# Eight gathers ahead, shared chunks inside attention, and GpSimd forming eight units' products in a gated cross-attention and expert block

## The diff under test

Gathers get eight row buffers in place of four. GpSimd no longer sums nine units: for eight units ScalarE copies the bank into SBUF (`conv_out`), GpSimd multiplies that copy by the query rows (`mul_unit`), and VectorE sums all 32 units. VectorE takes three of GpSimd's products of context rows, two of the four normalised query samples and one of the two transposed query copies of the first half; GpSimd takes the counting of the first half's choices, ScalarE copies the logits and the first ranks out of their banks. The first half's ranks and `place(0)` go behind the last unit; `sh_gu(0)` and `sh_mul(0)` go inside attention, `sh_gu(1)` to `sh_gu(3)` ahead of the second half's `rows_T`. The first load of the convolution matrices is cut in two, and `prepare_T(0)` goes ahead of `unit(0)`.

```diff
-    RX, RY = 4, 4
+    RX, RY = 8, 4
...
+        rank_sb = sb("rank_sb", [P, QB, E])
...
-            prod = early("prod", [P, 3, HD, NC, HD])
+            prod = early("prod", [P, 4, HD, NC, HD])
+            conv = early("conv", [P, 2, NE * NC])
...
-        on_pool = (8, 11, 14, 17, 20, 23, 25, 27, 29)
+        on_pool = (8, 11, 14, 16, 19, 22, 25, 28)
...
-            sp.dma_start(toep[:, 0:QH], ker[:, 0:QH]).then_inc(in_toep[0], 16)
+            sp.dma_start(toep[:, 0:2], ker[:, 0:2]).then_inc(in_toep[0], 16)
+            sp.dma_start(toep[:, 2:QH], ker[:, 2:QH]).then_inc(in_toep[1], 16)
...
-            def sum_unit(v):
-                pool.wait_ge(unit_read, v + 1)
+            def mul_unit(v):
+
+                n = by_pool(v)
+                pool.wait_ge(conv_ready, n + 1)
+                if n:
+                    pool.wait_ge(oT_shared, n)
                 g, h = divmod(v, UNITS)
-                p = prod[:, v % 3]
-                nc.gpsimd.tensor_tensor(p[:, :, :, 0:4], p[:, :, :, 0:4], p[:, :, :, 4:8], ALU.add).then_inc(halved, 1)
-                pool.wait_ge(halved, 2 * by_pool(v) + 1)
-                nc.gpsimd.tensor_tensor(p[:, :, :, 0:2], p[:, :, :, 0:2], p[:, :, :, 2:4], ALU.add).then_inc(halved, 1)
-                pool.wait_ge(halved, 2 * by_pool(v) + 2)
-                nc.gpsimd.tensor_tensor(oT[:, g, :, h * HD:(h + 1) * HD].rearrange("p n j -> p j n"), p[:, :, :, 0],
-                                        p[:, :, :, 1], ALU.add).then_inc(oT_shared, 1)
+                if g == 0:
+                    pool.wait_ge(t_out, 1)
+                    pool.wait_ge(t_out_dve, 1)
+                else:
+                    pool.wait_ge(t_out, 1 + NB)
+                q = qT[:, g, h * HD:(h + 1) * HD]
+                o = conv[:, n % 2].rearrange("p (i j n) -> p i j n", j=LO, n=NC)
+                to = prod[:, 3]
+                for n in range(2):
+                    nc.gpsimd.tensor_tensor(to[:, 0:LO, :, n * LO:(n + 1) * LO].rearrange("p j n i -> p j i n"), o[:, n * LO:(n + 1) * LO],
+                                            q[:, n * LO:(n + 1) * LO].unsqueeze(1).broadcast_to((P, LO, LO, NC)),
+                                            ALU.mult).then_inc(conv_read, 1)
+                nc.gpsimd.tensor_tensor(to[:, LO:HD].rearrange("p j n i -> p j i n"), o[:, LO:].rearrange("p i j n -> p j i n"),
+                                        q.unsqueeze(1).broadcast_to((P, LO, HD, NC)), ALU.mult).then_inc(conv_read, 1)
...
+            def count_choices(g):
+
+                bs = slice(QB * g, QB * (g + 1))
+                two = halves(g)
+                pool.wait_ge(onehot_ready, g + 1)
+                nc.gpsimd.tensor_tensor(two, onehot[:, :, 0:2], onehot[:, :, 2:4], ALU.add).then_inc(paired, 1)
+                pool.wait_ge(paired, 1)
+                with nc.allow_low_precision(reason="counts of at most one"):
+                    nc.gpsimd.tensor_tensor(chosen[:, bs], two[:, :, 0], two[:, :, 1], ALU.add).then_inc(chosen_ready, 1)
...
             add_skip(0)
-            for hc in range(1, HC):
+            add_skip(1)
+            add_skip(2)
+            for hc in range(2, HC):
                 pairs(0, hc, (0, 1, 2))
-                add_skip(hc)
-            pool.wait_ge(skip_added, HC)
+                add_skip(hc + 1)
+            pool.wait_ge(skip_added, HC + 1)
             pairs(1, 0, (0, 1, 2))
-            sum_unit(8)
+            mul_unit(8)
             pairs(1, 1, (0, 1))
-            sum_unit(11)
+            mul_unit(11)
             pairs(1, 1, (2,))
             pairs(1, 2, (0,))
-            sum_unit(14)
+            mul_unit(14)
             pairs(1, 2, (1, 2))
-            sum_unit(17)
-            pairs(1, 3, (0, 1))
-            sum_unit(20)
-            pairs(1, 3, (2,))
+            mul_unit(16)
+            pairs(1, 3, (0, 1, 2))
+            mul_unit(19)
             low_part(0)
-            sum_unit(23)
             low_part(1)
-            sum_unit(25)
+            mul_unit(22)
             low_part(2)
-            sum_unit(27)
             low_part(3)
-            sum_unit(29)
+            mul_unit(25)
+            count_choices(0)
+            mul_unit(28)
             scale_rows(0)
...
-                for b in range(QB * g, QB * (g + 1)):
+                for b in range(QB * g, QB * g + (GB if g == 0 else QB)):
...
+            def conv_out(v):
+                n = by_pool(v)
+                act.wait_ge(unit_done, v + 1)
+                if n >= 2:
+                    act.wait_ge(conv_read, 3 * (n - 1))
+                A(conv[:, n % 2], unit_bank(v)[:, 0:NE * NC], ACT.Copy).then_inc(conv_ready, 1)
...
+            def logits_out(g):
+                act.wait_ge(logits_done, g + 1)
+                A(arg[:, QB * g:QB * (g + 1), 0:NR], B_LOG[:, 0:QB * 64].rearrange("p (b n) -> p b n", b=QB)[:, :, 0:NR],
+                  ACT.Copy).then_inc(log_copied, 1)
+
+            def ranks_out():
+                act.wait_ge(rank_done, 1)
+                A(rank_sb[:], B_RANK[:, 0:QB * 64].rearrange("p (b n) -> p b n", b=QB)[:, :, 0:E], ACT.Copy).then_inc(rank_copied, 1)
...
             roots(0)
             rows(0)
+            conv_out(22)
+            conv_out(25)
             rows_T_out(0, 0)
             rows_T_out(0, 1)
             stage(0)
+            logits_out(0)
+            conv_out(28)
             base(0)
             choice_numbers(0)
+            ranks_out()
+            sh_silu(0)
+            sh_silu(1)
+            A(primed[:, 1:2], primed[:, 0:1], ACT.Sqrt)
             roots(1)
             rows(1)
             rows_T_out(1, 0)
             rows_T_out(1, 1)
-            sh_silu(0)
-            sh_silu(1)
+            sh_silu(2)
+            logits_out(1)
+            sh_silu(3)
             choice_numbers(1)
+            act.wait_ge(log_copied, 2)
             A(half_tanh[:], arg[:, :, E], ACT.Tanh, scale=0.5).then_inc(half_ready, 1)
-            sh_silu(2)
             base(1)
-            sh_silu(3)
             sh_silu(4)
             sh_silu(5)
...
             def unit_sum(v):
+                g, h = divmod(v, UNITS)
                 if v in on_pool:
-                    return
-                g, h = divmod(v, UNITS)
-                dve.wait_ge(unit_read, v + 1)
-                V.tensor_reduce(oT[:, g, :, h * HD:(h + 1) * HD].rearrange("p n j -> p j n"),
-                                prod[:, v % 3], AX.X, ALU.add).then_inc(oT_ready, 1)
+                    dve.wait_ge(conv_read, 3 * (by_pool(v) + 1))
+                    p, done = prod[:, 3], oT_shared
+                else:
+                    dve.wait_ge(unit_read, by_dve(v + 1))
+                    p, done = prod[:, by_dve(v) % 3], oT_ready
+                V.tensor_reduce(oT[:, g, :, h * HD:(h + 1) * HD].rearrange("p n j -> p j n"), p, AX.X, ALU.add).then_inc(done, 1)
...
             def choose(g):
-                dve.wait_ge(logits_done, g + 1)
-                if g:
-                    dve.wait_ge(tok_hot_ready, g)
-                    dve.wait_ge(k_hot_ready, TOPK * g)
                 qs = slice(QB * g, QB * (g + 1))
-                log = B_LOG[:, 0:QB * 64].rearrange("p (b n) -> p b n", b=QB)
+                dve.wait_ge(log_copied, g + 1)
+                log = arg[:, qs]
                 for j in range(QB):
                     step(V.max(top[:, QB * g + j], log[:, j, 0:E]))
-                step(V.tensor_copy(arg[:, qs, 0:NR], log[:, :, 0:NR]))
                 settle()
                 for j in range(QB):
                     step(V.max_index(topi[:, QB * g + j], top[:, QB * g + j], log[:, j, 0:E]))
                 settle()
-                step(V.tensor_tensor(onehot[:], expert_no[:].unsqueeze(1).unsqueeze(1).broadcast_to((P, QB, TOPK, E)),
-                                     topi[:, qs, 0:TOPK].unsqueeze(3).broadcast_to((P, QB, TOPK, E)), ALU.is_equal))
-                settle()
-                with nc.allow_low_precision(reason="counts of at most one"):
-                    V.tensor_reduce(chosen[:, qs], onehot[:].rearrange("p b k e -> p b e k"), AX.X, ALU.add).then_inc(chosen_ready, 1)
+                if g:
+                    dve.wait_ge(tok_hot_ready, 1)
+                    dve.wait_ge(k_hot_ready, TOPK)
+                V.tensor_tensor(onehot[:], expert_no[:].unsqueeze(1).unsqueeze(1).broadcast_to((P, QB, TOPK, E)),
+                                topi[:, qs, 0:TOPK].unsqueeze(3).broadcast_to((P, QB, TOPK, E)), ALU.is_equal).then_inc(onehot_ready, 1)
+                if g:
+                    two = halves(1)
+                    dve.wait_ge(onehot_ready, 2)
+                    step(V.tensor_tensor(two, onehot[:, :, 0:2], onehot[:, :, 2:4], ALU.add))
+                    settle()
+                    with nc.allow_low_precision(reason="counts of at most one"):
+                        V.tensor_tensor(chosen[:, qs], two[:, :, 0], two[:, :, 1], ALU.add).then_inc(chosen_ready, 1)
...
             def place(g):
-                dve.wait_ge(rank_done, g + 1)
```

(169 more changed lines are left out.)

14 lines of the change are left out of this document (7 added, 7 removed).

## What the kernel has to compute

```python
def xattn(k, v, q, ssm_kernel, D, head_dim):            # k = v = ctx, q = layernorm(x)
    kv = jnp.einsum('bhil,bhjl->bijhl', k_, v_)          # 16 heads of 8 rows, L = 256
    y = causal_convolution(kv, ssm_kernel)               # by FFT in the reference
    out = y + kv * D[None, None, None, :, None]
    return jnp.einsum('bijhl,bhil->bjhl', out, q_)

def ffn(inp, ...):                                       # 1024 tokens of width 256
    x = w_norm * inp * rsqrt(mean(inp * inp) + EPS)
    probs = softmax(x @ w_router)                        # 32 experts
    w_topk, sel = top_k(probs, 4)
    # rank of each choice in its expert, at most CAP = 128 slots
    y = einsum(silu(buf @ w_gate) * (buf @ w_up), w_down)   # F = 176, each expert
    out = scatter_add(w_topk * y)
    sh = silu(x @ sw_gate) * (x @ sw_up) @ sw_down       # FS = 704
    return inp + out + sigmoid(x @ w_shared_gate) * sh

x = x + tanh(g_xattn) * xattn(ctx, ctx, layernorm(x), ...)   # x is 8 x 128 x 256
x = x + tanh(g_ffn) * ffn(layernorm(x), ...)
```

## Baseline

| | before |
|---|---|
| median of 3 runs, us | 249.23 (248.54 to 255.82) |
| profiled execution, us | 248.18 |
| its span, us | 246.0 |
| mean granted TensorE clock | 0.924 of full speed |
| busy PE / DVE / ACT / POOL, us | 197.6 / 127.0 / 79.8 / 123.6 |
| chain that ended last | PE 48%, DVE 18%, DMA 18%, POOL 6%, issue 6%, ACT 3% |

### One profiled run, no edit

One profiled execution on the slowest core, in us unless ns is written; L12 is line 12 of the kernel. 1 busy time (PEld: TensorE's weight loads), 2 busy tenths in 40 slices (PEclk: granted clock), 3 DMA queues, 4 the chain that ended last, 5 costly groups with the idle time before them and its releaser, 6 DMA issues.

```text
span 246.0 us, 3011 instructions
## 1 busy us (share of the span) xinstructions
PE 197.6 (80%) x900; PEld 148.6 (60%) x900; DVE 127.0 (52%) x347; ACT 79.8 (32%) x187; POOL 123.6 (50%) x143
## 2 busy tenths in 40 slices
PE   0295888659708689999996969878888999899992
PEld 0172555437507477787774747666666777688871
DVE  2459999997995628521433221313131323135885
ACT  2934360035300371501343322424332444361100
POOL 3599699567448041420357373757574774410000
PEclk9999999967955957999998897999999999999997
DMA  6999993000059970110239495888883322139902
GB/s 143 360 391 344 334 385 141 4 1 0 1 171 306 287 264 24 31 57 0 64 104 308 135 296 188 236 282 239 275 246 103 107 89 70 52 120 354 312 15 85
DMA packets 21119, 42.59 MB, mean 173 GB/s; under 512 B 3062, under 2 KB 14267, under 8 KB 21104
## 3 DMA queue, kind: packets, MB, share of 16 engines
q1 hardware_dynamic: 17456, 34.05, 42.9%
q0 software_dynamic: 3072, 8.08, 10.4%
q10 hardware_dynamic: 576, 0.27, 0.5%
HBM read 32.22 MB, written 10.49 MB: 174 GB/s over the span
## 4 chain that ended last, share of the span: by engine, by line
PE 48%; DVE 18%; DMA 18%; POOL 6%; issue 6%; ACT 3%; SPq 0%; DVEq 0%; POOLq 0%
DMA toep<-z_scratch,row_of 15%; PE bank L915 12%; PE bank L991 9%; PE bank L928 8%; PE bank L1012 6%; DVE prod L568 3%; DMA toep<-in_L_xattn_ssm_kernel 3%; PE bank L839 3%; POOL kv L249 3%; DVE prod L570 3%; PE bank L979 2%; PE bank L870 2%; DVE oT L578 2%; POOL y_scratch L325 2%; DVE slot_hot L648 1%
## 5 line engine op out<-in xcount | busy, mean ns | idle before, releaser
L325 POOL DMA_INDIRECT y_scratch<-toep,row_to x32 | 32.6, 1018 | 31.0 <-ACT toep L462 23.7
L839 PE MATMUL bank<-kv,toep 128*128 128x384 f32 x64 | 29.5, 545 | 21.5 <-POOL toep L276 11.6
L320 POOL DMA_INDIRECT toep<-z_scratch,row_of x32 | 31.3, 977 | 25.3 <-PE bank L979 12.8
L709 DVE TENSOR_TENSOR act_u<-act_g,bank 128x176 f32<-128x176 f32 x32 | 10.8, 337 | 54.2 <-ACT act_g L456 54.2
L991 PE MATMUL bank<-wgu,xeT 128*128 128x352 f32 x80 | 28.2, 476 | 0.0
L915 PE MATMUL bank<-xs_hi,sgu_hi 128*128 128x512 f32 (+1 forms) x48 | 21.5, 448 | 7.1 <-DVE xs_lo L687 7.1
L839 PEld LDWEIGHTS bank<-kv,toep 128*128 128x128 f32 x64 | 10.6, 200 | 25.8 <-issue 24.5
L249 POOL TENSOR_TENSOR kv<-ctxT 128x512 f32<-128x512 f32 x21 | 25.4, 1233 | 0.1
L928 PE MATMUL bank<-sdn,sa 128*128 128x256 f32 (+1 forms) x96 | 24.7, 404 | 0.0
L568 DVE TENSOR_TENSOR prod<-bank,qT 128x128 f32<-128x128 f32 x64 | 19.7, 386 | 5.7 <-ACT qT L396 5.7
L696 DVE TENSOR_TENSOR sa<-kv,bank 128x512 f32<-128x512 f32 (+1 forms) x12 | 8.1, 685 | 27.0 <-PE bank L915 13.6
(11 more groups left out here) (112 smaller groups left out, 337.3 us busy)
## 6 DMA issues: line engine op xcount, KB each, us to landing
wgu<-in_w_gate_up SPq DMA_DIRECT2D x10, 704.0 KB
kv<-in_w_gate_up SPq DMA_DIRECT2D x6, 704.0 KB
y_scratch<-zeros SPq DMA_DIRECT2D x1, 4096.0 KB, 24.9
kv<-y_scratch SPq DMA_DIRECT2D x8, 512.0 KB, 7.6
wdn<-in_L_ffn_w_down SPq DMA_DIRECT2D x10, 352.0 KB
kv<-in_L_ffn_w_down SPq DMA_DIRECT2D x6, 352.0 KB
toep<-in_L_xattn_ssm_kernel SPq DMA_DIRECT2D x4, 512.0 KB, 9.2
z_scratch<-z SPq DMA_DIRECT2D x2, 512.0 KB, 7.4
```

The source lines that it names most:

```text
L320: nc.gpsimd.indirect_dma_start(xe[:, e % RX], None, z_dram, bass.IndirectOffsetOnAxis(ap=row_of[:, e:e + 1], axis=0)).then_inc(in_xe[e % R ...
L325: nc.gpsimd.indirect_dma_start(y_dram, bass.IndirectOffsetOnAxis(ap=row_to[:, e:e + 1], axis=0), ye[:, e % RY], None, bounds_check=TOPK * ...
L839: T.matmul(o, toep[:, h, 0:P], pairs, start=True, stop=False)
```

## On the chip

Change in run time: -10.9%.

The changed kernel takes 220.43 us (median of 4 runs, 220.08 to 222.78) against 248.88 us for the kernel before beside it. The ratio is 0.891, 95% interval 0.880 to 0.903. The profiled execution took 220.14 us with a span of 218.1 us and a mean granted clock of 0.961 (before: 0.924). Executions of the kernel before differ by up to 6% (241.5 to 255.8 us over all sets of runs, the longer ones mostly at the lower granted clock), so where a median and the fastest runs tell different sizes, both are given.

The account below looks back on a forecast made before the run. Bounds in turn: VectorE in attention, TensorE's shared chunks before the first expert, late gathers in the expert loop. 4 + 1 + 3 + 9 + 10 + 1 = 28 us off 249.2, about 221; with 2 us allowed, 223 us, range 215 to 236.

Parts of the forecast that it names:

- Gathers: Expert loop: TensorE waits 9.9 us for gathers, five times; eight buffers should remove nearly all of it.
- 1 us for GpSimd: Expert loop: GpSimd, busy with a gather and a scatter per expert, may give 1 us back.
- The second term: Expert loop: perhaps 2 us of half-clock work behind the waits for gathers goes too.
- The start of the first expert: Before the expert loop: row numbers plus a gather of some 9 us should set the start; about 9 us gained.
- Attention: VectorE has no gaps there; moving `place(0)` out gains about 4 us, earlier query transposes perhaps another 1 us.
- The exchange: Attention: eight units' products to GpSimd save VectorE 7.4 us, nine sums return 5.2 us; worth about nothing alone.
- The chunk that stood alone: Behind attention: first shared chunk, 5.0 us on the chain, moves inside; one of about 3 us stays; 3 us gained.
- 2 us of allowance: Whole kernel: 2 us added to the forecast time for order and clock losses.
- the first unit's products: Start of attention: query transposes ahead of the first unit may give 1 us.

## Afterwards

### Why the forecast time held, and which of its steps did not

The main cause of the 28 us is two parts of the change that touch the gathers and TensorE's order, not the exchange between VectorE and GpSimd. Eight row buffers are worth 8 to 13 us: the changed kernel with four buffers took 233.5 us against 220.4 us, and the kernel before with eight took 234.3 us against 247.0 us beside it (medians; by the fastest runs 233.0 against 241.5 us). The shared chunks ahead of the row numbers are worth 8 us: with chunks 2 to 5 put back behind them the changed kernel took 228.6 us, and its first expert started 8.6 us later.

**Gathers, foreseen at 10 us of waits and 2 us of half clock, less 1 us for GpSimd.** Right, and a little short in the two traces. The loop fell from 98.2 to 84.1 us. TensorE had waited 9.9 us for gathered rows, and its busy time in the loop fell from 87.1 to 83.0 us for the same work. That is 9.9 + 4.1 = 14.0 us, which leaves nothing for GpSimd. The second term, twice what was foreseen, goes with the clock: behind two of the five waits the granted clock was at its lower level (0.52 from 133.3 to 136.4 us, 0.50 from 147.4 to 150.5 us), and there the gate matmuls of an expert took 2.35 us, against 1.19 us at the full clock. The Trainium skill, page "TensorE: Matmul & The Clock Gate", section "HAM oscillation — how this bites in real kernels", describes this: a wait for data lets the clock fall, so that the next stretch starts slow, again and again. The trace agrees in part: 0.88 granted from 134 to 161 us before, 1.00 through the loop after, but behind the other three waits of the kernel before, all of about 2 us, the clock stayed at 1.00.

How the wait came about can be read in the trace before (GpSimd's scatter at L325 and gather at L320, then TensorE's transposes of the rows at L979 and gate matmuls at L991):

```profile
124.84 1.02 POOL L325 DMA_INDIRECT y_scratch<-toep,row_to  x1 [3.71 <-ACT toep L462]
126.17 0.98 POOL L320 DMA_INDIRECT toep<-z_scratch,row_of  x1 [0.30 <-issue]
```
```profile
133.30 0.70 PE bank L979 x2
134.00 2.35 PE bank L991 x4
```

This is the gather for expert 7, counted from 0. In GpSimd's order it stands behind the first scatter, for which GpSimd waited 3.7 us. When it was issued TensorE was at the rows of expert 5 (126.18 us), two experts of 2.5 us each ahead; the gather landed 7.1 us after the start of its issue, and TensorE waited 1.9 us. Its row buffer had been free since the rows of expert 3 were read at 121.6 us. Issued then, it would have landed at about 128.7 us, before TensorE was ready at 131.4 us (an estimate from these rows). So gathers issued ahead of the scatters might have done with four buffers; that was not tried.

**The start of the first expert, foreseen at 9 us gained because a gather of 9 us would set it.** The gain was 10.4 us, by another reason. The gather does not set the start: the first one is issued at 98.1 us, right behind the row numbers, and lands 3.2 us later, at 101.3 us, while TensorE goes from the last chunk to its transposes at 102.4 us without a wait. The 7.1 us that the forecast took were read from the loop, where the DMA moved 225 to 253 GB/s. From 98 to 112 us it moved 93 GB/s, and the gathers issued there landed in 2.8 us (median of 11). In the kernel before the five issued up to 118 us took 2.8 us as well, so the right number was in its trace. Over the 14 gathers and 3 scatters issued from 97 to 120 us:

```profile
DMA to landing us min/median/max: 2.7/3.0/6.6
```

What sets the start is TensorE's own work behind the row numbers, 15.2 us before and 4.9 us after. The half clock ahead of the row numbers was a lesser part: with useless matmuls that kept the clock full, the kernel before started its first expert 2.4 us earlier, and in that run's chain a table load, `sh_silu` and `sh_mul` stood ahead of the choices instead.

**Attention, foreseen to end 5 us earlier because VectorE has no gaps there and `place(0)` leaves it.** This step failed: the last sum ends 0.9 us earlier in the two traces, and that is within what executions differ by (76.6 to 77.9 us in three with the changed attention, 77.5 and 81.0 us in two with the attention of the kernel before). VectorE's busy time did fall, from 60.1 to 57.0 us between 15 us and the last sum. But from the first half's output to its choices a chain of small steps over VectorE, ScalarE and TensorE sets the pace, VectorE waits 3.0 us in it, and the change made that chain longer: the transposes of the first half's rows began at 57.2 us before and at 60.1 us after. The costliest link is one `tensor_scalar` of four elements, which took 3.06 us after, while GpSimd ran two subtractions from 49.4 to 52.7 us. In the kernel before it took 1.19 us, beside one GpSimd instruction that ended with it:

```profile
50.52 1.22 POOL L249 TENSOR_TENSOR kv<-ctxT 128x512 f32<-128x512 f32 x1
50.59 1.19 DVE L599 TENSOR_SCALAR rv_in<-mv 128x4 f32<-128x4 f32 x1
```

Holding the two subtractions back until VectorE had passed brought the second half's output forward by 2.9 us, to 74.5 us, and the kernel to 216.9 us (not run beside the changed kernel, which took 220.4).

The Trainium skill, page "SBUF — State Buffer", section "Who interferes with whom", says that `tensor_scalar` can enter a mode that excludes GpSimd, and that the one that comes second is blocked for the whole instruction of the first. The run with the later subtractions agrees (0.17 us instead of 3.06 us), but in the changed kernel the wait lasted over two GpSimd instructions of 1.64 us, not one.

**The exchange, foreseen to be worth nothing.** Not refuted, and not settled. With it undone the second half's output is added at 75.3 instead of 77.3 us and the kernel takes 217.9 us (not run beside the changed kernel). One reason shows in the rows: a unit on TensorE waits 1.7 us for ScalarE's copy of a bank, and the transposes of the first half's rows stand behind that unit. The forecast had left this wait out. But the small `tensor_scalar` was reached 1.7 us later with the exchange undone (51.36 instead of 49.68 us), and it took 1.04 us instead of 3.06 us, ending with the first of GpSimd's two subtractions and not with the second. Without that stall the two would be level at the transposes of rows (an estimate: 1.7 us later into the chain, 1.7 us less behind it). No run has the exchange undone and the subtractions held back.

**The chunk that stood alone, foreseen at 3 us.** The stretch from the last sum to the second half's output fell by 1.8 us. VectorE's wait there went from 2.5 to 0.2 us; `sh_mul(1)`, 0.7 us, now stands in it. More could not be had: the chunk's 5.0 us began at 74.5 us, 3.0 us before VectorE's last sum ended, and 5.0 us less the 3 us of the chunk that stays is 2 us, not 3. Nor did the chunk have to move for it. With useless matmuls ahead of it in the kernel before, which kept the clock full, the output was added 0.75 us after the last sum, as it is after the change; so these 1.8 us go with the half clock (0.50 granted from 74.4 to 77 us in the kernel before, 1.00 with the useless matmuls).

So the terms were 5 + 3 + 9 + 11 = 28 us, less 2 us of allowance, and the traces have 0.9 + 1.8 + 0.5 + 10.4 + 14.1 + 0.3 = 28.0 us. That the sum came out to the microsecond is luck: terms that were too large by 4 and by 1 us met two that were too small by 2 and by 3, and each trace is one execution of a kernel whose runs differ by some us.

Left open: the first unit's products start 1.0 us later than before (16.1 against 15.1 us), where the forecast had them 1 us earlier. They stand behind two VectorE products of context rows that took 3.09 us beside GpSimd's of the same kind, where two alone had taken 1.28 us. The same section of the Trainium skill's page "SBUF — State Buffer" says that a VectorE instruction with two inputs in SBUF meets GpSimd's reads, which would fit; it was not tried by itself.

### What to carry to other kernels

Where one engine issues both the loads of later steps and the stores of earlier ones, look up how many steps ahead of its use a load is really issued, and compare that with its time to landing: with four buffers the late gather was issued two steps ahead, 5.0 us at 2.5 us a step, and took 7.1 us to land. It was issued that late because it stood behind a store that waited for its result. Take the time to landing from the stage where the load will stand: 2.8 us ahead of the expert loop, 6.7 us within it. Independent TensorE work belongs ahead of the result that the next stage waits for, where the engine idles, and not behind it. Work taken from a busy engine is worth something only if that engine sets the end of the stage: look first for the chain of small steps that runs through the stage, and for what the helping engine's copy makes others wait for.

### What was not expected of the hardware

A VectorE instruction on four elements took 3.06 us while GpSimd ran back to back, and 0.17 us when it did not. Gathers of 128 rows landed in 2.8 us ahead of the loop, with the DMA at 93 GB/s, and in 6.5 us within it, at just over 300 GB/s (medians). In the traces with eight buffers the granted clock stayed at 1.00 through the loop, and in those with four it fell to between 0.88 and 0.94 in stretches, though the work is the same.
